# A graph network's attention loop: loads merged, and some issued by another engine

## The diff under test

`attention` issues 25 loads a group in place of 31: words of the same shape share a table, and marks come in one load from a table that holds a tile's marks once per head, in BF16. `prepare` stores BF16 marks from GpSimd, and `neighbours` reorders them and writes the copies per head, in its SyncE queue. The four attribute loads of a group are issued by ScalarE, a group ahead, behind its query drains. Cut to its core:

```diff
 # prepare
+            @block.gpsimd:  # mark_t is F32, marks is BF16
+                pool.wait_ge(vec, 14 + 3)
+                for m in range(4):
+                    pool.dma_start(marks[:, m, :].rearrange("(c p) e -> p c e", p=P), mark_t[:, m]
+                                   ).then_inc(marks_stored, 16)
+                pool.wait_ge(marks_stored, 64)
             @block.sync:
-                for m in range(4):
-                    sp.dma_start(marks[:, m, :].rearrange("(c p) e -> p c e", p=P), mark_t[:, m]
-                                 ).then_inc(prep_stored, 16)
 # neighbours, SyncE
-                steps(sp, NG, 2, 2, 1, body)
+                def spread_marks(at):
+                    sp.dma_start(e["head_marks"][bass.ds(at, 16)],
+                                 e["mark_rows"][bass.ds(at, 16), :].rearrange("t (a x) -> t a x", a=1)
+                                 .to_broadcast([16, 8, 4 * P])).then_inc(marks_spread, 16)
+                body(Step(0, 0, 2))
+                body(Step(0, 1, 2))
+                for k in range(4):
+                    for q in range(4):
+                        sp.dma_start(to_place[:, q, k, :], by_place[:, k, q, :]).then_inc(marks_placed, 16)
+                sp.wait_ge(marks_placed, 16 * 16)
+                pairs = (NG - 3) // 2
+                with sp.Fori(0, pairs) as u:
+                    body(Step(u + 1, 0, 2))
+                    spread_marks(u * 16)
+                    body(Step(u + 1, 1, 2))
+                body(Step(0, NG - 1, 2))
+                for i in range(pairs, TP // 16):
+                    spread_marks(i * 16)
+                sp.wait_ge(marks_spread, 16 * (TP // 16))
 # attention, SyncE
                 def load_cols(n):
-                    sp.dma_start(src_idx[:, i, :], src_cols[:, tiles]).then_inc(cols_in[i], 16)
-                    sp.dma_start(q_start[:, i, :], spans[0:1, tiles]).then_inc(cols_in[i], 16)
+                    sp.dma_start(edge_words[:, i], edge_cols[:, :, tiles]).then_inc(cols_in[i], 16)
-                def load_attr(n, u):
-                    wait_alone(sp, attr_filled[u], n.plus(-1).count(), passed)
-                    ...
                 def load_words(n):
-                    sp.dma_start(neg_rel[:, i, :], neg_cols[:, tiles]).then_inc(words_in[i], 16)
-                    sp.dma_start(window[:, i, :, :], spans[:, tiles].rearrange("(a w) t -> a w t", a=1)).then_inc(words_in[i], 16)
-                    sp.dma_start(begun[:, i, :], joint[tiles].rearrange("(a t) -> a t", a=1).to_broadcast([P, A])
-                                 ).then_inc(words_in[i], 16)
+                    sp.dma_start(put_words[:, i], put_cols[:, :, tiles]).then_inc(words_in[i], 16)
+                    sp.dma_start(tile_words[:, i], tile_rows[:, tiles].rearrange("(a w) t -> a w t", a=1)
+                                 .to_broadcast([H, 4, A])).then_inc(words_in[i], 16)
                 def load_marks(n):
-                    for s in range(S):
-                        sp.dma_start(mark[s * Q:(s + 1) * Q, b, :, :].rearrange("p m e -> p (m e)"),
-                                     tiles[s].rearrange("k (a x) -> k a x", a=1).to_broadcast([B, H, 4 * P])
-                                     ).then_inc(mark_in[b], 16)
-                    sp.dma_start(whole_row[:, b, :, :], ...).then_inc(mark_in[b], 16)
+                    sp.dma_start(mark[:, b, :, :].rearrange("p m e -> p (m e)"),
+                                 head_marks[bass.ds(n.g * A, A)].rearrange("t h x -> (t h) x")).then_inc(mark_in[b], 16)
                 def body(n):
-                    load_attr(n, 0)
                     load_rel(n)
-                    load_q(n, 0)
-                    load_attr(n, 1)
-                    load_q(n, 1)
+                    wait_alone(sp, cols_in[n.slot], n.landed(16), passed)
+                    start = load_starts(sp, regs, edge_words[0:1, n.slot, 1, :], N)
+                    load_q(n, 0, start)
+                    load_q(n, 1, start)
                     load_words(n)
                     load_marks(n)
 # attention, ScalarE
+                def load_attr(n, u):
+                    rows = edge_attr[bass.ds(n.g * AP, AP), :].rearrange("(q s p) f -> q p s f", q=B, p=P)
+                    for h in range(2):
+                        act.dma_start(attr[:, u, :, h, :], rows[2 * u + h]).then_inc(attr_in[u], 16)
                     if new:
                         attr_drain(m, 0)
                         q_drain(m, 0)
+                    if has(m.plus(1)):
+                        load_attr(m.plus(1), 0)
                     ...
                     if new:
                         attr_drain(m, 1)
                         q_drain(m, 2)
+                    if has(m.plus(1)):
+                        load_attr(m.plus(1), 1)
```

More of the change, by code:

```diff
@@ L124, in build_gnn @@
     rel_flat = nc.dram_tensor("rel_flat", (TP * P,), BF16).ap()
[L125 to L128, removed]
+    marks = nc.dram_tensor("marks", (TP, 4, P), BF16).ap()
+    mark_rows = nc.dram_tensor("mark_rows", (TP, 4 * P), BF16).ap()
+    head_marks = nc.dram_tensor("head_marks", (TP, 8, 4 * P), BF16).ap()
+    edge_cols = nc.dram_tensor("edge_cols", (P, 2, TP), I32).ap()
+    put_cols = nc.dram_tensor("put_cols", (P, 2, TP), F32).ap()
     starts = nc.dram_tensor("starts", (TP,), I32).ap()
-    spans = nc.dram_tensor("spans", (2, TP), I32).ap()
+    tile_rows = nc.dram_tensor("tile_rows", (4, TP), I32).ap()
     rel_sum = [nc.dram_tensor(f"rel_sum{r}", (N + P, D), F32).ap() for r in range(REPLICAS)]
@@ L168, in prepare @@
     src, dst, edge_weight = e["src"], e["dst"], e["edge_weight"]
-    dst_pad, src_flat, rel_flat, marks, whole = e["dst_pad"], e["src_flat"], e["rel_flat"], e["marks"], e["whole"]
-    src_cols, starts, spans, rel_sum = e["src_cols"], e["starts"], e["spans"], e["rel_sum"]
+    dst_pad, src_flat, rel_flat, marks = e["dst_pad"], e["src_flat"], e["rel_flat"], e["marks"]
+    edge_cols, starts, tile_rows, rel_sum = e["edge_cols"], e["starts"], e["tile_rows"], e["rel_sum"]
     iota_i, iota_n, part_i, part = e["iota_i"], e["iota_n"], e["part_i"], e["part"]
@@ L207, in prepare @@
             "filled", "loaded", "padded", "prep_stored"))
+        marks_stored = sem("marks_stored")
         iota_done, const_done, vec, turned, copied = (sem(n) for n in (
@@ L248, in _ @@
                                  ).then_inc(prep_stored, 16)
-                    sp.dma_start(spans[0].rearrange("(c p e) -> p c e", p=P, e=1), first_ti[:]
+                    sp.dma_start(tile_rows[0].rearrange("(c p e) -> p c e", p=P, e=1), first_ti[:]
                                  ).then_inc(prep_stored, 16)
@@ L253, in _ @@
                 sp.wait_ge(vec, 14 + 3)
-                for m in range(4):
-                    sp.dma_start(marks[:, m, :].rearrange("(c p) e -> p c e", p=P), mark_t[:, m]
-                                 ).then_inc(prep_stored, 16)
                 with nc.allow_non_contiguous_dma(reason="one word for each tile, once"):
                     sp.dma_start(e["joint"].rearrange("(c p e) -> p c e", p=P, e=1), joint_t[:]).then_inc(prep_stored, 16)
[L259 to L263, removed]
+                    sp.dma_start(tile_rows[2].rearrange("(c p e) -> p c e", p=P, e=1),
+                                 mark_t[:, 2, :, P - 1:P].bitcast(I32)).then_inc(prep_stored, 16)
+                    sp.dma_start(tile_rows[3].rearrange("(c p e) -> p c e", p=P, e=1),
+                                 mark_t[:, 3, :, 0:1].bitcast(I32)).then_inc(prep_stored, 16)
+                sp.wait_ge(prep_stored, 16 * (6 + ZC * REPLICAS + 4))
             @block.vector
@@ L339, in _ @@
                 act.wait_ge(copied, NC)
-                act.dma_start(e["neg_cols"], neg_first[:]).then_inc(prep_stored, 16)
+                act.dma_start(e["put_cols"][:, 0, :], neg_first[:]).then_inc(prep_stored, 16)
                 act.dma_start(e["q_rows"][N:N + P, :], zeros[:, 0:P]).then_inc(prep_stored, 16)
                 act.wait_ge(vec, 18)
-                act.dma_start(src_cols, src_t[:].rearrange("p c e -> p (c e)")).then_inc(prep_stored, 16)
+                act.dma_start(edge_cols[:, 0, :], src_t[:].rearrange("p c e -> p (c e)")).then_inc(prep_stored, 16)
 def neighbours(nc, e):
@@ L379, in neighbours @@
         added = [sem(f"added{r}") for r in range(REPLICAS)]
+        marks_placed, marks_spread = sem("marks_placed"), sem("marks_spread")
         PER = G // REPLICAS
@@ L385, in _ @@
                 regs = [sp.alloc_register(f"x_start{j}") for j in range(G)]
+                by_place = e["marks"].rearrange("(g k s) m e -> g k s (m e)", k=4, s=4)
+                to_place = e["mark_rows"].rearrange("(g s k) x -> g s k x", k=4, s=4)
                 sp.dma_start(start_row[:], starts[0:T].rearrange("(a t) -> a t", a=1)).then_inc(starts_in, 16)
-                sp.dma_start(first_q[:], e["spans"][0].rearrange("(p q j) -> p q j", q=8, j=4)).then_inc(firsts_in, 16)
```

(81 more changed lines are left out.)

4 lines of the change are left out of this document (removed).

## The program it belongs to

```python
def _L0_gnn_ref(embeddings, edge_row, edge_col, edge_val, W1, W2):
    gathered = embeddings[edge_col] * edge_val[:, None]
    relevant = segment_sum(gathered, edge_row, N)
    return relevant @ W1 + relevant * embeddings @ W2

def _L1_gnn_ref(x, edge_attr, Wq, bq, Wk, bk, Wv, bv, We, be, Wo, bo, edge_index):
    src, dst = edge_index                      # 8 heads (H) of 16 (DH)
    q, k, v = (x @ W + b for each of q, k, v).reshape(N, H, DH)
    e = (edge_attr @ We + be).reshape(-1, H, DH)
    logits = ((q[dst] * k[src]).sum(-1) + (q[dst] * e).sum(-1)) * DH ** -0.5
    ex = exp(logits - segment_max(logits, dst, N)[dst])
    attn = ex / segment_sum(ex, dst, N)[dst]
    out = segment_sum(attn[..., None] * v[src], dst, N).reshape(N, D)
    return out @ Wo + bo

x = layernorm(x + _L0_gnn_ref(x, src, dst, edge_weight, W1, W2))
x = layernorm(x + _L1_gnn_ref(x, edge_attr, ..., (src, dst)))
```

## The kernel as it stood

| | |
|---|---|
| time, median of 3 runs | 11120.28 us (11118.39 to 11125.09) |
| the profiled execution: time, span | 11131.17 us, 11129.5 us |
| PE / DVE / ACT / POOL busy, whole span | 61% / 45% / 25% / 75% |
| PE / DVE / ACT / POOL busy, 6420 to 10800 us (attention) | 3803.84 / 2678.12 / 1674.92 / 3161.73 of 4380 us |
| mean granted TensorE clock, 6420 to 10800 us | 0.90 |
| mean busy share of the DMA engines, 6420 to 10800 us | 0.73 |

### One profiled run, no edit

One profiled execution on the slowest core, in us unless ns is written; L12 is line 12 of the kernel. 1 busy time (PEld: TensorE's weight loads), 2 busy tenths in 40 slices (PEclk: granted clock), 3 DMA queues, 4 the chain that ended last, 5 costly groups with the idle time before them and its releaser, 6 DMA issues. The chain is left out here.

```text
span 11129.5 us, 205665 instructions
## 1 busy us (share of the span) xinstructions
PE 6786.3 (61%) x45360; PEld 5644.0 (51%) x45360; DVE 5028.4 (45%) x19347; ACT 2784.0 (25%) x5002; POOL 8297.9 (75%) x6569
## 2 busy tenths in 40 slices
PE   1444444444444444444444578888888888888887
PEld 1334333443443343343334456666666666666666
DVE  2333333333333333333333656666666666666665
ACT  1111111111111111111111123333333333333333
POOL 1888888888888888888888467777777777777771
PEclk7666666666666666666666888999989998899997
DMA  9666666666666666666666667777777777777773
GB/s 212 105 106 106 106 105 107 105 105 107 106 106 106 107 105 105 107 106 106 105 107 105 192 194 208 205 204 206 206 205 205 206 202 206 205 205 204 206 207 82
DMA packets 2266460, 1664.97 MB, mean 150 GB/s; under 512 B 763524, under 2 KB 2024262, under 8 KB 2265830
## 3 DMA queue, kind: packets, MB, share of 16 engines
q0 software_dynamic: 628992, 668.10, 36.2%
q1 hardware_dynamic: 1631218, 963.68, 30.6%
q10 hardware_dynamic: 5877, 29.94, 0.7%
HBM read 1376.17 MB, written 284.55 MB: 149 GB/s over the span
## 5 line engine op out<-in xcount | busy, mean ns | idle before, releaser
L499 POOL DMA_INDIRECT rel_sum<-sums,row x3224 | 5007.6, 1553 | 1201.6 <-issue 619.5
L1125 POOL DMA_INDIRECT kv<-kv_rows,src_idx x3232 | 3211.8, 994 | 1211.2 <-issue 955.1
L450 PE MATMUL coef_ps<-same,spread 128*128 128x128 f32 x6448 | 1634.8, 437 | 3542.5 <-DVE spread L418 2985.3
L450 PEld LDWEIGHTS coef_ps<-same,spread 128*128 128x128 f32 x6448 | 1423.7, 325 | 3719.1 <-DVE spread L418 3158.2
L432 DVE TENSOR_TENSOR row<-moved,src_col 128x8 int32<-128x8 f32 x403 | 69.3, 172 | 3787.8 <-DMA rel_sum<-sums,row 3787.8
L1160 PE MATMUL ring_ps<-pick,q_win 128*128 128x128 f32 x6464 | 1058.3, 313 | 402.2 <-DMA q_win<-q_rows 276.1
L418 DVE TENSOR_SCALAR spread<-iota_n,rel_col,w_col 128x128 f32<-128x128 f32 x3224 | 1219.1, 383 | 0.0
L1160 PEld LDWEIGHTS ring_ps<-pick,q_win 128*128 128x128 f32 x6464 | 895.3, 214 | 610.9 <-issue 424.9
L414 DVE SCALAR_TENSOR_TENSOR same<-src_bc,src_col,later 128x128 f32<-128x128 f32 x3224 | 1119.7, 347 | 180.4 <-DVE row L432 164.0
L478 ACT ACTIVATE sums<-sum_ps 128x512 f32<-128x512 f32 x806 | 437.6, 594 | 2888.8 <-DMA rel_sum<-sums,row 2886.8
L1225 PE MATMUL out_ps<-put,kv 128*128 128x128 f32 x6464 | 1005.5, 303 | 107.8 <-ACT acc L1506 97.8
(11 more groups left out here) (171 smaller groups left out, 6250.7 us busy)
## 6 DMA issues: line engine op xcount, KB each, us to landing
q_win<-q_rows SPq DMA_DIRECT2D x3232, 64.0 KB
src_bc<-src_flat SPq DMA_DIRECT2D x403, 512.0 KB, 4.1
x_win<-in_x SPq DMA_DIRECT2D x3224, 64.0 KB
rel<-rel_flat SPq DMA_DIRECT2D x202, 512.0 KB
attr<-in_edge_attr SPq DMA_DIRECT2D x804, 128.0 KB
kv<-kv_rows,src_idx POOLq DMA_INDIRECT x3232
mark<-marks SPq DMA_DIRECT2D x808, 64.0 KB
rel_sum<-sums,row POOLq DMA_INDIRECT x3224, 3.3
```

What stands on the lines that cost most here:

```text
L450: last = nc.tensor.matmul(coef_ps[k][:, i, :], spread[:, b, j, :], same[:, b, j, :], start=True, stop=True)
L499: pool.indirect_dma_start(out=rel_sum[r], out_offset=bass.IndirectOffsetOnAxis(ap=row[:, b, j:j + 1], axis=0), in_=sums[:, b, j, :], in_of ...
L1125: pool.indirect_dma_start(out=kv[:, 2 * i + u, j, :], out_offset=None, in_=kv_rows, in_offset=bass.IndirectOffsetOnAxis(ap=src_idx[:, i, t ...
```

## Timing with the edit

Faster: a run takes 1.6% less time than it did.

The changed kernel takes 10950.01 us (median of 4 runs, 10942.21 to 10958.52) beside 11122.69 us before (4 runs, 11118.39 to 11131.54): a ratio of 0.9844, 95% interval 0.9827 to 0.9861, or 173 us less. The profiled execution took 10954.41 us, its span is 10952.7 us.

The account below looks back on a forecast made before the run. The prediction took TensorE's chain to set attention's pace, held up by late query windows, with GpSimd's gathers just below. From 11120 us it took 210 gained and added 60 of costs: 10970 us, range 10880 to 11090.

Parts of the forecast that it names:

- 210 us gained in attention: Attention: the group falls to near 20.9 us, 1.05 us less on each of 202 groups, 210 us in all.
- 60 us lost ahead of it: Stages ahead of attention: 40 us longer preparation and 20 us in the neighbour stage, added to the time.
- Query windows come late because SyncE issues everything in one order: Attention, SyncE's queue: marks and attributes go ahead of the query windows, for which TensorE waited 223.4 us, 1.40 a group.
- TensorE's 1.40 us a group of waiting for them go: Attention: with fewer issues on SyncE, queries should arrive in time and TensorE's wait of 1.40 us a group vanish.
- TensorE's chain sets the pace before the change: Attention: GpSimd waits 1.26 us a group for TensorE to free a buffer; the gathers stand just below TensorE's chain.
- over 5 us: Attention, SyncE's queue: four attribute issues, three of four mark loads and three small ones leave, over 5 of 22 us.
- In the group read from the trace the marks take SyncE until 8513.39, and the attributes follow at 8518.58: Attention, SyncE's timeline: marks from 8509.75, attributes, then eight query windows from 8521.64 to 8525.62; TensorE stands until 8529.07.
- The gathers stop the group near 20.9 us: Attention: once TensorE's wait goes, GpSimd's gathers limit the group near 20.9 us, against 21.94 before.
- Preparation loses 40 us to GpSimd's converting mark stores: Preparation: four mark stores, issued by SyncE in 20.40 us before, move to GpSimd and convert to BF16; 40 us longer.
- The copies of marks cost the neighbour stage 20 us, at worst 4%: Neighbour stage: copies add 27 MB, 20 us; at worst scatters lose 4% (232 us); slower by over 0.2% had chance 0.09.
- ScalarE issues the attributes mostly where it waits for TensorE: Attention: ScalarE gains 0.49 us an issue from the moved attribute loads, mostly in places where it waits for TensorE.

## Afterwards

### Why the prediction was right, and where it was wrong

The prediction was 10970 us, from 210 us gained in attention and 60 us lost ahead of it; measured were 10950.01. The direction and the sum came out. But what held the kernel before was another thing than it named, its gain was too large, and neither of its two costs appeared; the errors of gain and costs partly offset each other, so that the sum came this near is in part luck.

**The main cause: before the change SyncE's queue was full, and the change takes it below the time that GpSimd needs to issue a group's gathers.** A group took 21.94 us before, and three groups of SyncE's queue in the trace 66.16 us, 22.05 each: 31 loads a group, the waits between them, and a gap of about 3 to 3.7 us at the end of every loop of three groups. Apart from that gap no pause between different loads varied by more than 0.15 us in 69 groups, so SyncE stood still for no other engine. After, SyncE waits for buffers, and GpSimd issues without a break: 20.92 us of a group of 21.03. Every way of shortening SyncE's queue gave the whole gain, to within 0.1%, or more: merging the loads and leaving the attributes with SyncE 10950.74 and 10957.6 us (two more executions took 13297.6 and 15241.62 us, for a cause that stays open), moving the attributes alone 10948.17 us, and leaving out five implied waits with all 31 loads in place 10898.04 us. Relieving the other two suspects, the load on the DMA engines and GpSimd, did nothing before the change: with gathers of half the rows the old kernel took 1.0007 times its time, though the load fell from 205 to 157 GB/s and GpSimd only waited longer (220.3 us, not 200.5).

Point by point:

- *Query windows come late because SyncE issues everything in one order, and TensorE's 1.40 us a group of waiting for them go.* Right: the wait of 223.4 us in 3500 is gone.
- *TensorE's chain sets the pace before the change.* Wrong as the last word: its chain was held by SyncE's queue, which had no room. The prediction subtracted "over 5 us" from a queue that it never added up; the sum would have shown a queue as long as the group.
- *In the group read from the trace the marks take SyncE until 8513.39, and the attributes follow at 8518.58.* The rows were read as a queue of issues alone. 3.59 us of that stretch are the gap at the loop's end, in which SyncE issued nothing. The profile's queue for instructions moved 267 packets in 53.2 turns of the loop before, and 29 in the whole span after; that they were SyncE's program is inferred. The Trainium skill's page "Runtime: NRT & Kernel Launch", section "Instruction fetch mechanics", says that a taken branch to a target outside the two-page window stops execution until that page is fetched. The trace fits this, with 3.24 and 3.59 us at two loop ends of the old kernel and 0.26 to 0.70 us where its loop had five waits a group less; no run shows the pages themselves.
- *The gathers stop the group near 20.9 us, 210 us gained.* Right in kind, mis-sized in amount: the group came to 21.03 us and attention lost 180.76 us. The rows it read give 20.6 us of gathers and gaps, and the 0.3 us it added stand on no row. Measured were 20.92 us of gathers and gaps, since a gather's issue took 1010 ns and not 993 (16 x 17 ns = 0.27 us a group), and 0.11 us of waiting for TensorE. That this is the new limit is shown: with gathers of half the rows (971 ns) the changed kernel fell to 20.42 us a group and 10833.21 us.
- *Preparation loses 40 us to GpSimd's converting mark stores.* Wrong: it ended 4.95 us earlier. GpSimd issued the four stores in 7.04 us beside SyncE's other stores; in SyncE's queue they had taken 20.40 us ahead of them.
- *The copies of marks cost the neighbour stage 20 us, at worst 4%.* Wrong: first to last scatter went from 5989.99 to 5991.59 us.
- *ScalarE issues the attributes mostly where it waits for TensorE.* It cost no time, as forecast: with the attributes back on SyncE the changed kernel took the same (in the two executions that agree). But only one of the two pairs a group, some 0.97 us each, took the place of waiting for TensorE (665.1 us of 3500 ahead of ScalarE's query copies, and 830.7 with the attributes on SyncE); the other shows as more idle time put down to "issue" ahead of the copies into `acc` (332.9 and 173.3 us).

So the change did more than the time needed. Either half of it was enough, and its halved mark bytes were not what counted: with the old marks and only the attributes moved the time was the same. What stays open is the share of the gap at the loop's end against that of the issues and waits. Adding 36 semaphore increments a group to the changed kernel was to bring the gap back and did not, and the kernel with five waits less cut gap and waits together. From its trace, about 2.9 us of the 5.58 saved in three groups are the gap and about 1.8 the waits. An estimate from that: without the gap alone SyncE would have come to about 21.1 us a group, and without the waits alone to about 21.5, both short of GpSimd's 20.7 to 20.9.

### What to carry to other kernels

Add up what a queue of loads does in one turn of the loop, its issues, its waits and the gap at the loop's end, and compare it with the turn: a queue shows no busy time in the profile, so a full one looks like late data on the engine that waits. Once the sum is below the next limit, further cuts bring nothing; here the smallest edit, five implied waits left out, did better than merging, converting and moving loads. When a gap returns once per loop, look at the packets of the instruction queue.

### What the runs showed of the hardware that was not expected

A gather's issue on GpSimd is not a constant. With the same 128 rows it took 1009 to 1010 ns in the changed kernel and in the two with half of the change, 1004 ns with the increments added to SyncE's queue, 993 ns in the kernel before, and 989 ns where SyncE kept all 31 loads and five waits a group were left out. The 21 ns between 1010 and 989, times 16 gathers and 202 groups, are 68 us; the profiled executions of these two kernels differ by 65 us. From 7000 to 8000 us most gathers took 0.95 us in either kernel, but 20% of 761 took over 1.1 us (up to 1.47) after the change and 13% of 775 in the other. The faster one moved more bytes (217 against 207 GB/s), so it is not the load on the DMA engines as a whole; why was not tried. Halving a gather's rows saved it only 39 of 1010 ns after the change, and 9 of 993 before it.
